# Expert blocks in the same program as the attention: the first eight from a partial table, the last two groups routed under them, weights streamed from HBM

## The edit

One program and one loop per engine: the attention loop ends after 67 steps, and the expert blocks follow in each engine's own order with no boundary. After 13 groups a first plan (`plan(late=False)`) picks the first eight blocks among those slots that are already full; a second plan lists the rest, once groups 14 and 15 are routed. The routing of groups 14 and 15 that remained after step 66 is done in pieces inside blocks 0 to 6. Weights `wi` (384 KB) and `wo` (576 KB) are no longer held in SBUF but loaded from HBM for each block into two buffers; `wi_rest` stays in SBUF. Setup tiles of the attention share their room with the expert tiles. The diff, cut to its core:

```diff
--- before.py
+++ after.py
+EARLY = 8
+SNAP = 13
+MAIN = B + 3
+PLAN = 18
...
-    with ExitStack() as both:
-        ident = both.enter_context(nc.sbuf_tensor("ident", [128, 128], F32))
-        w = ExpertWeights(nc, both, wi, wo)
-        lists = BlockLists(nc, both)
-        with ExitStack() as ctx:
-            r = Router(nc, ctx, tab_dram, lists)
-            attention(nc, ctx, x, W1, W2, b2, memory, Wq, bq, Wk, bk, Wv, bv, Wo, bo, Wr,
-                      ident, r, w, xs_dram, out)
-        with ExitStack() as ctx:
-            experts(nc, ctx, ident, lists, w, xs_dram, tab_dram, out)
+    with ExitStack() as ctx:
+        ident = ctx.enter_context(nc.sbuf_tensor("ident", [128, 128], F32))
+        w = RestWeights(nc, ctx, wi)
+        lists = BlockLists(nc, ctx)
+        r = Router(nc, ctx, tab_dram, lists)
+        blocks = Experts(nc, ctx, ident, lists, w, xs_dram, tab_dram, out, wi, wo)
+        program(nc, ctx, x, W1, W2, b2, memory, Wq, bq, Wk, bk, Wv, bv, Wo, bo, Wr,
+                ident, r, w, blocks, xs_dram, out)
...
+    setup.close()
+    blocks.allocate(nc, ctx)
...
-        for t in range(ITER):
+        for t in range(MAIN):
...
+            if t == MAIN - 3:
+                sp.wait_ge(pt_ready, B - 3)
+                sp.wait_ge(filled, 16 * (5 + E))
+                sp.wait_ge(routing.lists_ready, 1)
+                sp.wait_ge(routing.sent[0], (SNAP + 1) // 2 * 256)
+                sp.wait_ge(routing.sent[1], SNAP // 2 * 256)
+                for b in range(2):
+                    blocks.load_weights(sp, b)
+                    blocks.load_places(sp, b)
+                for b in range(2, 4):
+                    blocks.load_places(sp, b)
+        for n in range(MAIN - 9, B - 4):
+            store_rows(n)
+        for b in range(2, NB):
+            if b == 3:
+                for n in range(B - 4, B):
+                    store_rows(n)
+            if b == 4:
+                routing.write(sp, G - 2)
+            if b == 6:
+                routing.write(sp, G - 1)
+            blocks.load_weights(sp, b)
+            if b + 2 == EARLY:
+                sp.wait_ge(routing.written, 16 * E * (G - FILED))
+                sp.wait_ge(routing.sent[1], (SNAP + 1) // 2 * 256)
+            if b + 2 < NB:
+                blocks.load_places(sp, b + 2)
...
+            if t == MAIN - 2:
+                for i in range(4):
+                    pool.wait_ge(x_stored[i], 32 * SNAP)
+                blocks.gather(pool, 0)
+            if t == MAIN - 1:
+                blocks.gather(pool, 1)
+        deviation(G - 1)
+        routing.dispatch(pool, FILED - 1, range(12, 16))
+        for b in range(NB):
+            if b + 2 == EARLY:
+                for i in range(4):
+                    pool.wait_ge(x_stored[i], 32 * (B // 4))
+            if b + 2 < NB:
+                blocks.gather(pool, b + 2)
+            if b == 0:
+                routing.contents(pool, G - 2)
+                for i in range(4):
+                    pool.wait_ge(h2_stored[i], 16 * (B // 4))
+            if b == 3:
+                routing.contents(pool, G - 1)
+            blocks.add(pool, b)
+        pool.wait_ge(blocks.added, 48 * NB)
...
+        blocks.high_wi(act, 0)
+        blocks.high_wo(act, 0)
+        blocks.high_x(act, 0)
+        for b in range(NB):
+            if b == 2:
+                routing.exponentials(act, G - 1)
+            blocks.high_hidden(act, b)
+            if b + 1 < NB:
+                blocks.high_wi(act, b + 1)
+                blocks.high_x(act, b + 1)
+                blocks.high_wo(act, b + 1)
+            if b == 0:
+                rows_out(MAIN - 8)
+            if b == 1:
+                for n in range(B - 4, B):
+                    rows_out(n)
+            blocks.gate_first(act, b)
...
+            piece = t - (SPG * (SNAP - 1) + 11)
+            if 0 <= piece < 4:
+                routing.plan(dve, False, piece)
...
-        routing.lists(dve)
+        blocks.low_wi(dve, 0)
+        blocks.low_wo(dve, 0)
+        blocks.low_x(dve, 0)
+        for b in range(NB):
+            if b == 2:
+                routing.places(dve, G - 1, blocks.ps_x[:, 0, :])
+                dve.wait_ge(filled, 16 * (5 + E))
+                routing.decode(dve, G - 2, blocks.ps_x[:, 1, 0:NV * RUN])
+            if b == 4:
+                routing.decode(dve, G - 1, blocks.ps_x[:, 1, 0:NV * RUN])
+            blocks.low_hidden(dve, b)
+            if b + 1 < NB:
+                blocks.low_wi(dve, b + 1)
+                blocks.low_x(dve, b + 1)
+                blocks.low_wo(dve, b + 1)
+            if b == 0:
+                routing.homes(dve, G - 2)
+                scaled_logits(G - 1)
+            if b == 1:
+                dve.wait_ge(lg_kept, G)
+                routing.first_choice(dve, G - 1)
+                routing.second_choice(dve, G - 1)
+            if b == 2:
+                routing.homes(dve, G - 1)
+            if b == 3:
+                for piece in range(4):
+                    routing.plan(dve, True, piece)
+            blocks.gate_second(dve, b)
...
+        pe.wait_ge(h_ready, B)
+        pe.wait_ge(qT_cp, B)
+        blocks.transpose_x(pe, 0)
+        pe.wait_ge(xyT_cp, B)
+        pe.wait_ge(exp_done, B)
+        pe.wait_ge(v_cp, B)
+        for b in range(NB):
+            blocks.hidden(pe, b)
+            if b == 2:
+                pe.wait_ge(routing.route, (G - 1) * STEPS + POS_READ)
+                pe.wait_ge(routing.table_ready, 1)
+            if b == 4:
+                pe.wait_ge(routing.table_ready, 2)
+            if b + 1 < NB:
+                blocks.transpose_x(pe, b + 1)
+            if b == 0:
+                pe.wait_ge(h2_ready, B)
+                pe.wait_ge(probsT_cp, B)
+                pe.wait_ge(pmT_cp, B)
+                pe.wait_ge(routing.route, (G - 2) * STEPS + POS_READ)
+            blocks.outputs(pe, b)
+            if b == 1:
+                pe.wait_ge(blocks.x_lo, b + 2)
+                routing.count(pe, G - 1, blocks.ps_x[:, 0, :])
+                routing.collect(pe, G - 2, blocks.ps_x[:, 1, 0:NV * RUN])
+            if b == 3:
+                pe.wait_ge(blocks.x_lo, b + 2)
+                routing.collect(pe, G - 1, blocks.ps_x[:, 1, 0:NV * RUN])
...
     def load(self, sp, e):
-        sp.dma_start(self.main[:, e * F:(e + 1) * F], self.wi_dram[e, 0:128, :]).then_inc(self.all_in, 16)
-        sp.dma_start(self.wo[:, e * FT * D:(e + 1) * FT * D].rearrange("p (f d) -> p f d", f=FT),
-                     self.wo_dram[e].rearrange("(f p) d -> p f d", p=128)).then_inc(self.all_in, 16)
...
+    def plan(self, dve, late, piece):
+        first = (PLAN + 3) * int(late)
+        def step(i, ins, go_on=False):
             ins.then_inc(self.list_steps, 1)
-            dve.wait_ge(self.list_steps, n[0])
-        dve.wait_ge(self.route, G * STEPS)
-        step(dve.tensor_tensor(self.more[:], self.spread(self.base[0:1, :], PER_EXPERT), self.thr[:], ALU.is_gt))
-        step(dve.tensor_reduce(self.cum[0][:, 8:16], self.more[:], AX.X, ALU.add))
-        for i, d in enumerate((1, 2, 4)):
-            src, dst = self.cum[i % 2], self.cum[1 - i % 2]
-            step(dve.tensor_tensor(dst[:, 8:16], src[:, 8:16], src[:, 8 - d:16 - d], ALU.add))
-        ends = self.cum[1][:, 8:16].unsqueeze(1).to_broadcast([1, NB, E])
-        step(dve.tensor_tensor(self.ge[:], self.spread(self.num[:], E), ends, ALU.is_ge))
-        step(dve.tensor_reduce(self.eb[:], self.ge[:], AX.X, ALU.add))
-        step(dve.tensor_tensor(self.ge_ends[:], self.ge[:], ends, ALU.mult))
-        step(dve.tensor_reduce(self.cb[:], self.ge_ends[:], AX.X, ALU.max))
-        step(dve.tensor_tensor(self.cb[:], self.num[:], self.cb[:], ALU.subtract))
-        step(dve.tensor_scalar(self.cb[:], self.cb[:], float(TB), None, ALU.mult))
-        step(dve.scalar_tensor_tensor(self.cb[:], self.eb[:], float(ECAP), self.cb[:], ALU.mult, ALU.add))
-        step(dve.tensor_scalar(self.out_lists.row[:], self.cb[:], float(E * ECAP), None, ALU.min))
-        step(dve.tensor_scalar(self.eb[:], self.eb[:], float(E - 1), None, ALU.min))
-        dve.tensor_scalar(self.out_lists.wi_at[:], self.eb[:], float(F), None, ALU.mult)
-        dve.tensor_scalar(self.out_lists.wo_at[:], self.eb[:], float(FT * D), None, ALU.mult).then_inc(self.lists_ready, 1)
-        dve.wait_ge(self.lists_ready, 1)
-def experts(nc, ctx, ident, lists, w, xs_dram, tab_dram, out):
-    def sb(name, shape, dt=F32):
-        return ctx.enter_context(nc.sbuf_tensor(name, shape, dt))
-    def psum(name, shape):
-        return ctx.enter_context(nc.psum_tensor(name, shape, F32))
-    def sem(name):
-        return ctx.enter_context(nc.semaphore(name))
-    tab = sb("tab", [128, 4, J, 2])
-    xrow = sb("xrow", [128, 3, J, DW])
-    xmain = [sb(f"xmain_{p}", [128, TB], F32R) for p in ("hi", "lo")]
-    xrest = [sb(f"xrest_{p}", [128, TB], F32R) for p in ("hi", "lo")]
-    hid = [sb(f"hid_{p}", [128, FT, TB], F32R) for p in ("hi", "lo")]
```

(193 more changed lines are left out.)

378 lines of the change are left out of this document (221 added, 157 removed).

## The program it belongs to

```python
h = tok(x)                                    # patches @ W1.T @ W2.T + b2
h = h + attn(_layernorm(h), memory, Wq, ...)  # per signal
def ffn(x):                                   # x: layernorm(h), groups of S = 1020 tokens
    probs = softmax(xg @ w_router)            # G = 16 groups, E = 8 experts
    gate, idx = jax.lax.top_k(probs, 2)
    mask = one_hot(idx_kf, E)
    prio = jnp.cumsum(mask, axis=1) * mask - 1   # place within the group and expert; C = 318
    ...
    h = jax.nn.relu(jnp.einsum('egcd,edf->egcf', expert_in, wi))
    expert_out = jnp.einsum('egcf,efd->egcd', h, wo)
    return jnp.einsum('gsec,egcd->gsd', combine, expert_out)
h = h + ffn(_layernorm(h))
```

## The kernel as it stood

| | |
|---|---|
| median of 3 runs | 1578.31 us |
| profiled execution | 1579.05 us, span 1577.3 us |
| PE busy | 1474.0 us (93%) |
| DVE busy | 1124.6 us (71%) |
| ACT busy | 953.6 us (60%) |
| POOL busy | 1149.6 us (73%) |
| HBM read / written | 56.90 MB / 58.49 MB |

### Profiler output for the unedited kernel

The page is one execution under the profiler, slowest core; times in us unless marked ns, Lnnn a source line. Parts: engine busy times, 40 slices in busy tenths (PEclk is TensorE's granted clock), DMA queues, the critical chain, the costliest instruction groups (busy, mean ns, idle before and its releaser), DMA issues.

```text
span 1577.3 us, 31419 instructions
## 1 busy us (share of the span) xinstructions
PE 1474.0 (93%) x9530; PEld 1432.0 (91%) x9530; DVE 1124.6 (71%) x3171; ACT 953.6 (60%) x2067; POOL 1149.6 (73%) x935
## 2 busy tenths in 40 slices
PE   5999999989994199999999999999999999999996
PEld 4899888889894099999999999999999999999996
DVE  3589989878887466666676666766676676666764
ACT  1577777667774056666566665656666566666653
POOL 2027777777777358878888888888888887888885
PEclk8899999999997599999999999999999999999998
DMA  1345776435443234545445445444545444444443
GB/s 41 115 140 116 129 152 128 82 74 94 88 79 75 65 75 92 106 95 103 104 94 104 98 98 107 93 103 94 105 99 99 104 94 103 98 99 106 92 105 48
DMA packets 171977, 153.67 MB, mean 97 GB/s; under 512 B 56498, under 2 KB 148529, under 8 KB 171810
## 3 DMA queue, kind: packets, MB, share of 16 engines
q0 software_dynamic: 60160, 63.58, 25.3%
q1 hardware_dynamic: 111650, 88.08, 21.2%
HBM read 56.90 MB, written 58.49 MB: 73 GB/s over the span
## 4 chain that ended last, share of the span: by engine, by line
PE 64%; issue 0%; DMA 0%; POOL 0%; DVE 0%; ACT 0%; SPq 0%; POOLq 0%
PE ps_hid L1434 31%; PE ps_y L1445 20%; PE ps_y L1447 9%; PE ps_xT L1419 4%; POOL out L1333 0%; DMA xrow<-normalized_tokens,tab 0%; DMA tab<-slot_table 0%; POOL xrow L1321 0%; DVE xmain_lo L1377 0%; ACT xmain_hi L1342 0%; DVE xrest_lo L1378 0%; SPq L1302 0%; DVE yrow L1406 0%; ACT yrow L1371 0%; ACT xrest_hi L1343 0%
## 5 line engine op out<-in xcount | busy, mean ns | idle before, releaser
L1333 POOL DMA_INDIRECT out<-yrow,tab x276 | 438.2, 1588 | 124.7 <-issue 102.0
L1445 PE MATMUL ps_y<-wout,hid_hi 128*128 128x384 f32 x1656 | 483.5, 362 | 0.0
L1321 POOL DMA_INDIRECT xrow<-normalized_tokens,tab x276 | 384.6, 1393 | 101.8 <-issue 72.9
L1398 DVE SCALAR_TENSOR_TENSOR hid_lo<-ps_hid,hid_hi 128x384 fp32r<-128x384 f32 x552 | 307.7, 558 | 198.0 <-ACT hid_hi L1363 198.0
L1447 PE MATMUL ps_y<-wout,hid_lo 128*128 128x192 f32 x1656 | 414.6, 250 | 0.0
L1363 ACT ACTIVATE hid_hi<-ps_hid 128x384 fp32r<-128x384 f32 x552 | 271.7, 492 | 221.9 <-PE ps_hid L1434 221.9
L1447 PEld LDWEIGHTS ps_y<-wout,hid_lo 128*128 128x128 f32 x1656 | 316.4, 191 | 0.0
L1445 PEld LDWEIGHTS ps_y<-wout,hid_hi 128*128 128x128 f32 x1656 | 311.0, 188 | 0.0
L1046 POOL DMA_INDIRECT slot_table<-entry,idx x224 | 226.4, 1011 | 67.5 <-issue 67.3
L1371 ACT ACTIVATE yrow<-ps_y,tab 128x192 f32<-128x192 f32 x276 | 116.5, 422 | 160.1 <-PE ps_y L1447 159.9
L1434 PE MATMUL ps_hid<-xmain_hi,wmain_hi 128*128 128x384 f32 x552 | 187.7, 340 | 2.1 <-DVE xrest_lo L1378 2.1
(11 more groups left out here) (288 smaller groups left out, 2813.8 us busy)
## 6 DMA issues: line engine op xcount, KB each, us to landing
wrest<-wi_rest_all SPq DMA_DIRECT2D x92, 384.0 KB, 3.0
out<-h SPq DMA_DIRECT2D x64, 192.0 KB
normalized_tokens<-xn SPq DMA_DIRECT2D x64, 192.0 KB
p<-in_x SPq DMA_DIRECT2D x127, 64.0 KB
wo_all<-in_L_ffn_wo SPq DMA_DIRECT2D x8, 576.0 KB
xrow<-normalized_tokens,tab POOLq DMA_INDIRECT x276, 3.3
out<-yrow,tab POOLq DMA_INDIRECT x276, 3.6
normalized_tokens<-xn SPq DMA_DIRECT2D x64, 64.0 KB
```

What stands on the lines that cost most here:

```text
L1321: pool.indirect_dma_start(xrow[:, b % 3, j, :], None, xs_dram, bass.IndirectOffsetOnAxis(ap=tab[:, b % 4, j, 0:1].bitcast(I32), axis=0), b ...
L1333: pool.indirect_dma_start(out, bass.IndirectOffsetOnAxis(ap=tab[:, b % 4, j, 0:1].bitcast(I32), axis=0), yrow[:, b % 2, j, :], None, bound ...
L1398: dve.scalar_tensor_tensor(hid[1][:, f, :], ps_h[:, f % 3, 0:TB], 0.0, hid[0][:, f, :].bitcast(F32), ALU.max, ALU.subtract).then_inc(h_lo, 1)
L1445: pe.matmul(ps_y[:, j, 0:2 * D], slots_f[0], wout[:, b % 2, f, :, :].rearrange("p h d -> p (h d)"), start=(f == 0), stop=False)
```

## Timing with the edit

Slower: a run takes 0.92% more time than it did.

The changed kernel takes 1593.65 us (median of 4 runs, 1590.04 to 1594.41) against 1578.64 us for the kernel before, measured beside it: ratio 1.0092, 95% interval 1.0074 to 1.011. It is 15 us slower, where 33 us less was forecast. The profiled execution has a span of 1591.4 us.

What follows compares the result with a forecast made beforehand. The prediction took TensorE to bound both stages and to be hardly busy in the seam between them. Its sum was 1578 - 50 (seam) + 17 (15 routing waits, 2 first plan) = 1545 us, range 1530 to 1575.

Steps and rivals of the forecast that it cites:

- the seam: Between last attention product and first expert product, 495 to 551 us: removing it gives back 50 us, first expert product near 501.
- the first plan: In the attention loop: the first plan adds 2 us.
- The routing under the blocks: Moved routing of the last two groups in five expert blocks: 2 to 4 us of TensorE waits each, 15 us in all.
- The streamed weights: Expert blocks: 960 KB more per block should land just in time, DMA share rising from 0.49 to about 0.85.
- The rival named: Expert blocks: landings slip past the slack, 0.5 us on 84 blocks is 42 us, about 1590 us; chance of slower 0.15.

## Afterwards

### Why the prediction was wrong

**The main cause.** The kernel came out 49 us above the forecast of 1545 us. The largest share, 19.7 us, is a term that the prediction put at nothing: streaming 960 KB of weights per block made the blocks longer, because token gathers that share the DMA engines with the weights land later than TensorE wants them. The DMA share rose from 0.49 to 0.74, 23 of the 84 blocks after the first seven took 11.4 to 12.4 us instead of 11.0, and TensorE's weight loads stood 17.7 us waiting for gathers. The other shares are 16 us in the early blocks and 13 us at the seam, less 2 us that had been put for the first plan. With the streaming left out from block 2 on, the changed kernel took 1564.1 us instead of 1593.65 and every late block 11.0 us (18.1 us of the gain lie there); with the streaming kept and the gathers issued a block earlier (the weights too, and the table writes moved, next paragraph) it took 1562.93 us, and every late block 11.0 us again. In reverse, the old kernel with nothing but the streaming added took 1605.3 us against 1579.48; there the streamed weights themselves came late, and hardly a gather. So the traffic as such costs TensorE nothing here; what costs is a distance between issue and use that fitted a quieter DMA. That in the changed kernel this distance is the gathers' is read from its waits; no run moved the gathers alone.

**The second cause.** Routing the last two groups under the first blocks, and the copies of their tables on SyncE, cost 30.9 us between blocks 1 and 7, where 15 were forecast. 18.9 of them are waits of TensorE and 9.0 are its hidden products, which ran longer because the granted clock fell after the waits. 9.4 of the 30.9 were SyncE's order: eight small writes, about 8 us in the queue, twice stood ahead of a block's weights. With the writes behind the weights the kernel took 1584.2 us, and those blocks 87.6 us instead of 97.0.

**The seam: right in kind, 13 us too large.** The prediction took 50 us for the removed seam, with the first expert product near 501 us. It stood at 513.71, so 37 us came back. The step that failed is the assumption that everything block 0 needs is there and only the weight splits remain on VectorE. The attention loop ended 3.6 us later than before, where 2 us had been put for the first plan. The table row was queued behind 1344 KB of weights and took 6.7 us to land, and the gather, which can't start without it, another 4 after its last issue. With the table rows loaded first, the first product stood at 507.71 instead of 513.46 us, still 6.7 us behind the forecast: the third gather, now beside the weights, held the transposes until 504.08, 5.9 us after TensorE's attention work. The Trainium skill, "DMA: Bandwidth & Descriptors", in the section on queues, rings and completion order, says that each engine consumes the descriptors of one queue row in ring order; the 3 KB row behind the weights agrees.

**The routing under the blocks: mis-sized.** The prediction put 2 to 4 us of TensorE waits on each of five blocks, 15 us in all, from VectorE's load alone. With the queue order mended there are still 21 us (87.6 against 66.1) in blocks 1 to 7. 13.0 of them are waits of TensorE, about what was forecast: 5.6 us a single wait for GpSimd's values of group 15, 3.0 us one for VectorE's choices of group 15, and 4.4 us two waits for hidden copies that come late behind VectorE's routing. Another 4.8 us are the hidden products (37.3 us busy against 32.5, granted clock 0.92 against 1.00), and most of the rest the products of the routing; the prediction put nothing for either. What was missed is that TensorE itself runs the count and the table products in its own order, so it waits for each step of the routing at a fixed place, in addition to VectorE being late for the block's own work. The 9 to 10 us of SyncE's queue were missed altogether.

**The streamed weights: the wrong distance was checked.** The prediction compared the landing of the weights with the 6 us that they have, found it just enough, and in the changed kernel that held: ScalarE waited 1.8 us for `wo` between 600 and 1500 us. It did not make the same comparison for the transfers that were there already. In the kernel before, the last gather of a block starts 4.8 us before its transposes (894.70 to 899.50) and the slowest landing was 4.3 us. The trace of before showed both numbers. In the changed kernel the gather's 6 us (624.69 to 630.87) no longer fit. The Trainium skill, "DMA: Bandwidth & Descriptors", in the same section, says that an engine takes turns, packet by packet, between the queue rows that have work; that the slowest gather took 6.2 us beside the stream (with the table writes moved) and 4.3 in the kernel before agrees, and the rule alone doesn't give the 2 us.

**The rival named.** The prediction gave 15% to a slower kernel, at about 1590 us, from landings slipping past the slack in 84 blocks at 0.5 us each. The time (1593.65) came out there, and the reason in outline, but that the numbers meet is luck: the landings that slipped were the gathers', they cost 0.23 us a block instead of 0.5 (20 us, not 42), and the start and the early blocks made up the rest. With a DMA share forecast at 0.85, the chance was too small: nothing in the profile of before said how landings behave at such a share, except the 10.6 us of one raw weight load.

### What to carry to other kernels

Before adding traffic to a loop that is bound by one engine, list for every transfer already in it the time from issue to first use against its slowest landing; the one with the smallest difference pays first, and it need not be the new one. Deeper rings and an earlier issue can then buy the difference back: here 6 table buffers instead of 4, together with a changed order on SyncE, turned +15 us into -16. A wait of the engine that bounds the loop is not the whole price either: in the early blocks here 18.9 us of TensorE's waits came with 9.0 us of products at a lower clock. A queue that issues in order is a resource like an engine: put small transfers that start a chain ahead of large ones, and rows of small writes that nobody waits for behind the loads of the next block.

### What the runs showed of the hardware

Two engines held each other up on small work. VectorE's comparison of 128x112 took 0.275 us in the attention stage and 0.263 us with the table writes put behind the weight loads, but 2.937 us where it ran beside GpSimd's product of 128x1600, and that product took 3.85 us instead of 2.87. The timeline of the changed kernel:

```profile
577.00 3.85 POOL L1204 TENSOR_TENSOR filed<-is_low,vals 128x1600 bf16<-128x1600 bf16 x1
578.04 2.94 DVE L1333 TENSOR_TENSOR more<-base,thresholds 128x112 f32<-128x112 f32 x1
```

The other way round, GpSimd's cast of 128x16 took 2.31 us instead of 0.24 while VectorE's 128x2048 comparison ran. The Trainium skill, "GPSIMD Engine Reference", section "Specifications", says that GpSimd shares its SBUF interfaces with VectorE and that VectorE instructions with two SBUF inputs contend with it; these rows agree.

TensorE was undisturbed by a DMA share of 0.75: it did the products of 84 blocks in 925.1 us, against 924.6 us at a share of 0.49.

The granted clock fell to 0.50, the lower of its two levels, behind single waits of a few us: after one of 3.48 us at 565.72 a 128x384 product took 0.53 us instead of 0.34, and the granted clock was back at 1.00 from 572 to 577 us.
